# Queries projected between the score blocks, the mask in two parts, values by quarter columns, and two tiles kept on the chip, in an attention and feed-forward layer on eight cores

### What does this kernel compute?

```python
def _local_window_attn(Q, K, V):              # window 256, 64 channels per head
    ...
    sc = jnp.einsum('bhnid,bhnjd->bhnij', Qb, Kw) / np.sqrt(D).astype(np.float32)
    sc = jnp.where(mask[None, None], sc, -jnp.inf)
    p = jax.nn.softmax(sc, axis=-1)
    out = jnp.einsum('bhnij,bhnjd->bhnid', p, Vw)
...
Q = (x @ wq) ...; K = (x @ wk) ...; V = (x @ wv) ...
local = _local_window_attn(Q, K, V)
GQ = (x @ wgq) ...; GK = _pool_to_latents(x @ wgk) ...; GV = _pool_to_latents(x @ wgv) ...
rem = softmax(mask(GQ @ GK.T / sqrt(64))) @ GV, then @ r_out_w
gl = jax.nn.sigmoid(jnp.einsum('bhsd,hd->bhs', Q, gate_local_w))[..., None]
gr = jax.nn.sigmoid(jnp.einsum('bhsd,hd->bhs', Q, gate_remote_w))[..., None]
out = gl * local + gr * rem
return out.transpose(0, 2, 1, 3).reshape(Bx, Sx, D_MODEL) @ w_out
...
for blk in range(3):                          # 4-bit weights with scales, plus a rank-32 part
    y = _qlora_linear(h, ...2 * blk...)
    y = gelu(_layernorm(y, ln_gamma[blk], ln_beta[blk]))
    h = _qlora_linear(y, ...2 * blk + 1...) + h
...
x = x + _L0_attn_ref(_layernorm(x, axis=-1), ...)
x = x + _L0_ffn_ref(_layernorm(x, axis=-1), ...)      # x: (16, 2048, 1024)
```

### What was edited?

Five things. In a slot, TensorE now runs gate broadcast, key projection, output projection, values of this pair, score blocks a and b, query projection, score block c; ScalarE follows that order. VectorE masks score blocks a and b at the end of a slot and block c at the start of the next. The values' matmuls write 32 output partitions each, not 64, so there are twice as many. In the first pass each tile's turn is followed by its own latent queries; tiles 0 and 1 stay in `XT` and the others go through the space of `wv`, which is loaded after the first pass; tiles 0 and 1 are neither stored nor reloaded. In the feed-forward part VectorE empties the bank of the second product before it scales two chunks of the next step.

```diff
--- before.py
+++ after.py
@@ -162,6 +162,9 @@
         xt = lambda par, c, o=0, n=512: XT[:, par * 4096 + c * 512 + o:par * 4096 + c * 512 + o + n]
+        xl = lambda j, o, n: (XT[:, j * 4096 + o:j * 4096 + o + n] if j < 2 else
+                              WA[:, 16384 + (j % 2) * 4096 + o:16384 + (j % 2) * 4096 + o + n])
 
@@ -374,7 +377,7 @@
                     for c in range(8):
-                        mm = t.matmul(u.ap, WB[:, c * 512 + oc * 128:c * 512 + oc * 128 + 128], xt(j % 2, c),
+                        mm = t.matmul(u.ap, WB[:, c * 512 + oc * 128:c * 512 + oc * 128 + 128], xl(j, c * 512, 512),
                                       start=(c == 0), stop=(c == 7))
@@ -474,10 +477,11 @@
                 for n, (kc, q0, nq, col) in enumerate(segs):
-                    for hh in range(2):
-                        vc = A_V + vslot(j, kc) * 1024 + (2 * p + hh) * 64
-                        mm = t.matmul(UO.ap[64 * hh:64 * hh + 64, q0 * 128:(q0 + nq) * 128], a(vc, 64),
-                                      a(pb + hh * 1536 + col, nq * 128),
+                    for k in range(4):
+                        vc = A_V + vslot(j, kc) * 1024 + p * 128 + 32 * k
+                        mm = t.matmul(UO.ap[32 * k:32 * k + 32, q0 * 128:(q0 + nq) * 128], a(vc, 32),
+                                      a(pb + (k // 2) * 1536 + col, nq * 128),
                                       start=(n == 0), stop=(n == len(segs) - 1))
@@ -609,8 +613,6 @@
                 kind, p = divmod(n, 8)
-                if n == 0:
-                    t.wait_ge(ld_xt[0], 16)
                 if p == 0:
@@ -620,12 +622,8 @@
             for j in range(JS):
-                if j == 0:
-                    for n in range(4):
-                        turn(0, n)
-                if j + 1 < JS:
-                    for n in range(4):
-                        turn(j + 1, n)
+                for n in range(4):
+                    turn(j, n)
                 lat_q(j, range(4))
@@ -682,32 +680,34 @@
                         mm.then_inc(u.filled)
-                if j + 1 < NJ:
-                    t.wait_ge(ld_xt[(j + 1) % 2], 16 * ((j + 1) // 2 + 1))
+                if 1 <= j < NJ - 1:
+                    t.wait_ge(ld_xt[(j + 1) % 2], 16 * ((j + 1) // 2))
                 for p in range(8):
...
                         project("k", wk, j + 1, p)
-                        project("q", wq, j + 1, p)
                     else:
                         y1(p // 4, 2 * (p % 4))
-                        y1(p // 4, 2 * (p % 4) + 1)
-                        if p == 5:
-                            stats(0)
                     if p in (1, 5):
...
                         wout(j - 2, p)
-                    if g + 1 < 8 * NJ:
-                        scores_a(g + 1)
-                        scores_b(g + 1)
                     if p == 0:
...
                     attend(g)
+                    if g + 1 < 8 * NJ:
+                        scores_a(g + 1)
+                        scores_b(g + 1)
+                    if j + 1 < NJ:
+                        project("q", wq, j + 1, p)
+                    else:
+                        y1(p // 4, 2 * (p % 4) + 1)
+                        if p == 5:
+                            stats(0)
                     if g + 1 < 8 * NJ:
@@ -751,12 +751,11 @@
                 u = S0 if n % 2 == 0 else S1
-                if j >= 2 and n == 0:
+                if j >= 4 and n == 0:
                     s.wait_ge(pooled, j - 1)
-                    s.wait_ge(st_xt[j % 2], 16 * (j // 2))
-                xo = (j % 2) * 4096 + n * 1024
+                    s.wait_ge(st_xt[j % 2], 16 * (j // 2 - 1))
                 s.wait_ge(u.filled, u.nth["tp", j, n])
-                s.activation(XT[:, xo:xo + 1024], u.ap, AF.Identity).then_inc(u.drained)
+                s.activation(xl(j, n * 1024, 1024), u.ap, AF.Identity).then_inc(u.drained)
 
@@ -892,13 +891,11 @@
             rstd_l(0)
-            for n in range(4):
-                turned(0, n)
             for j in range(JS):
+                for n in range(4):
+                    turned(j, n)
                 if j + 1 < JS:
                     rstd_l(j + 1)
-                    for n in range(4):
-                        turned(j + 1, n)
                 lat_q_evac(j)
@@ -946,23 +943,25 @@
                         k_evac(j + 1, p)
-                        evac(junit["q", j + 1, p], ("q", j + 1, p), a(A_Q + p * 512, 512))
                     else:
...
                         y1_evac(p // 4, 2 * (p % 4))
-                        y1_evac(p // 4, 2 * (p % 4) + 1)
-                    if p in (2, 6) and j < 4:
-                        centre(2 * j + p // 4)
-                    if g + 1 < 8 * NJ:
-                        exp_a(g + 1)
-                        exp_b(g + 1)
                     if j >= 1:
...
                     s.activation(a(A_O + p * 512, 512), UO.ap, AF.Identity).then_inc(UO.drained)
+                    if g + 1 < 8 * NJ:
+                        exp_a(g + 1)
+                        exp_b(g + 1)
+                    if p in (2, 6) and j < 4:
+                        centre(2 * j + p // 4)
+                    if j + 1 < NJ:
+                        evac(junit["q", j + 1, p], ("q", j + 1, p), a(A_Q + p * 512, 512))
+                    else:
+                        y1_evac(p // 4, 2 * (p % 4) + 1)
                     if g + 1 < 8 * NJ:
@@ -1045,13 +1044,12 @@
                 T = j % JS
-                par = j % 2
                 v.wait_ge(S0.drained, S0.nth["tp", j, 2])
...
                 xp = a(L_XP, 1024).rearrange("p (c d n) -> p c d n", c=8, d=2)
-                src = XT[:, par * 4096:par * 4096 + 4096].rearrange("p (c s w) -> p c s w", c=8, w=32)
+                src = xl(j, 0, 4096).rearrange("p (c s w) -> p c s w", c=8, w=32)
                 acc = LACC.rearrange("p (c s) -> p c s", c=8)
@@ -1103,18 +1101,23 @@
 
-            def mask_a(g):
+            def mask(g, runs):
+                p3 = a(A_P + (g % 2) * 3072, 3072).rearrange("p (h c) -> p h c", h=2)
+                for lo, hi in runs:
+                    m3 = MLOC[:, lo:hi].unsqueeze(1).broadcast_to((128, 2, hi - lo))
+                    op = v.tensor_tensor(p3[:, :, lo:hi], p3[:, :, lo:hi], m3, op=ALU.mult)
+                return op
+            def mask_ab(g):
+                v.wait_ge(S0.drained, S0.nth["sa", g])
+                v.wait_ge(S1.drained, S1.nth["sb", g])
+                mask(g, [(0, 1024)] if (g // 8) % JS else [(0, 384), (768, 1024)])
+            def mask_c(g):
                 v.wait_ge(S0.drained, S0.nth["sc", g])
-                p3 = a(A_P + (g % 2) * 3072, 3072).rearrange("p (h c) -> p h c", h=2)
-                if (g // 8) % JS:
-                    m3 = MLOC.unsqueeze(1).broadcast_to((128, 2, 1536))
-                    v.tensor_tensor(p3, p3, m3, op=ALU.mult).then_inc(p_masked)
-                else:
-                    v.wait_ge(S1.drained, S1.nth["sb", g])
-                    m3 = MLOC[:, 0:384].unsqueeze(1).broadcast_to((128, 2, 384))
-                    v.tensor_tensor(p3[:, :, 0:384], p3[:, :, 0:384], m3, op=ALU.mult)
-                    m3 = MLOC[:, 768:1536].unsqueeze(1).broadcast_to((128, 2, 768))
-                    v.tensor_tensor(p3[:, :, 768:1536], p3[:, :, 768:1536], m3, op=ALU.mult).then_inc(p_masked)
+                mask(g, [(1024, 1536)]).then_inc(p_masked)
 
@@ -1135,6 +1138,11 @@
             def mix(g):
+                spread(g)
+                v.drain()
+                add_sides(g)
+            def spread(g):
                 j, p = divmod(g, 8)
@@ -1145,7 +1153,11 @@
                 v.tensor_tensor(r4, f[:, :, 1, :], r4, op=ALU.mult).then_inc(S1.drained)
-                v.drain()
+            def add_sides(g):
+                j, p = divmod(g, 8)
+                o = a(A_O + p * 512, 512)
+                r = a(A_REM + p * 512, 512)
                 v.tensor_tensor(a(A_MIX + (j % 2) * 4096 + p * 512, 512), o, r, op=ALU.add).then_inc(mixed)
@@ -1234,20 +1246,28 @@
             v.drain().then_inc(cb_done)
+            mask_ab(0)
             for j in range(NJ):
...
                     g = 8 * j + p
-                    mask_a(g)
+                    if j >= 2:
+                        spread(g - 8)
+                    mask_c(g)
+                    if j == 1:
+                        spread(g - 8)
+                    if j >= 1:
+                        v.drain()
+                        add_sides(g - 8)
                     if p % 2 == 0 and 4 * (j - 2) + p // 2 - 1 >= 0:
                         norm_a(4 * (j - 2) + p // 2 - 1)
-                    if j >= 1:
-                        mix(g - 8)
                     if p in (1, 5):
...
                         factor_a(j)
+                    if g + 1 < 8 * NJ:
+                        mask_ab(g + 1)
                     if p in (0, 4):
@@ -1343,10 +1363,10 @@
                 for oc in range(4, 8):
+                    y2_evac(sn, oc)
                     if sn + 1 < 3 * NJ:
...
```

(24 more changed lines are left out.)

### What does the profiler show before the change?

The page is one execution under the profiler, slowest core; times in us unless marked ns, Lnnn a source line. Parts: engine busy times, 40 slices in busy tenths (PEclk is TensorE's granted clock), DMA queues, the critical chain, the costliest instruction groups (busy, mean ns, idle before and its releaser), DMA issues.

```text
span 1622.8 us, 28809 instructions; the slowest of 8 cores (1614.6 to 1622.8 us)
## 1 busy us (share of the span) xinstructions
PE 1511.7 (93%) x10170; PEld 697.5 (43%) x10170; DVE 990.3 (61%) x1485; ACT 877.9 (54%) x1274; POOL 110.9 (7%) x197
## 2 busy tenths in 40 slices
PE   3889999999999999999999989989999999999998
PEld 2444443444444444444444434434444444444444
DVE  6775222334555655656566756677777676766765
ACT  2477566655555545555565455655565655555542
POOL 3130000000000000000001000111000100000000
PEclk9999999999999999999999999999999999999999
DMA  9999716211223232323664665333121212232323
GB/s 147 189 191 208 161 52 150 70 56 31 76 69 95 69 102 76 107 70 76 117 130 80 118 132 105 65 77 61 51 55 33 59 40 49 83 106 91 124 98 124
DMA packets 100571, 153.93 MB, mean 95 GB/s; under 512 B 46880, under 2 KB 58704, under 8 KB 97232
## 3 DMA queue, kind: packets, MB, share of 16 engines
q0 software_dynamic: 34384, 64.51, 22.5%
q1 hardware_dynamic: 66048, 87.57, 18.9%
HBM read 124.70 MB, written 51.90 MB: 109 GB/s over the span
## 4 chain that ended last, share of the span: by engine, by line
PE 78%; ACT 5%; issue 4%; DMA 4%; DVE 4%; DVEq 3%; POOL 0%; ACTq 0%; POOLq 0%; SPq 0%
PE ps L567 20%; PE ps L597 12%; PE ps L438 11%; PE ps L539 7%; PE ps L549 7%; PE ps L602 7%; DMA AR<-x_in 3%; ACT AR L820 3%; PE ps L361 2%; PE ps L377 2%; PE ps L450 2%; DVEq L1148 2%; PE ps L479 1%; PE ps L526 1%; PE ps L580 1%
## 5 line engine op out<-in xcount | busy, mean ns | idle before, releaser
L567 PE MATMUL ps<-WA,WB 128*128 128x512 bf16 x1024 | 229.1, 381 | 5.8 <-DVE AR L1161 3.8
L438 PE MATMUL ps<-XT,WA 128*128 128x512 bf16 x1024 | 232.1, 380 | 0.1
L820 ACT ACTIVATE AR<-ps 128x1024 bf16<-128x1024 f32 (+2 forms) x192 | 180.9, 975 | 81.3 <-PE ps L450 81.1
L852 ACT ACTIVATE AR<-ps,CB 128x512 bf16<-128x512 f32 x176 | 120.8, 686 | 177.0 <-PE ps L567 176.3
L873 ACT ACTIVATE AR<-AR,LNB,LNG 128x512 bf16<-128x512 bf16 x176 | 134.0, 806 | 97.6 <-DVE AR L1272 97.6
L567 PEld LDWEIGHTS ps<-WA,WB 128*128 128x128 bf16 x1024 | 98.4, 98 | 127.0 <-issue 13.6
L438 PEld LDWEIGHTS ps<-XT,WA 128*128 128x128 bf16 x1024 | 95.5, 98 | 120.1 <-issue 12.9
L1111 DVE TENSOR_TENSOR AR<-AR,MLOC 128x3072 bf16<-128x3072 bf16 x48 | 84.4, 1757 | 89.7 <-ACT AR L820 89.7
L1261 DVE TENSOR_TENSOR AR<-AR 128x512 bf16<-128x512 bf16 x160 | 67.8, 424 | 101.0 <-ACT AR L852 98.7
L602 PE MATMUL ps<-XT,AR 128*128 128x512 bf16 x512 | 121.0, 379 | 3.3 <-ACT AR L873 2.1
L539 PE MATMUL ps<-WA,AR 128*128 128x512 bf16 x512 | 121.1, 379 | 0.9 <-ACT AR L852 0.9
(11 more groups left out here) (167 smaller groups left out, 2001.2 us busy)
## 6 DMA issues: line engine op xcount, KB each, us to landing
AR<-scT POOLq DMA_DIRECT2D x48, 512.0 KB, 7.9
y<-AR SPq DMA_DIRECT2D x32, 512.0 KB, 3.2
AR<-x_in POOLq DMA_DIRECT2D x63, 256.0 KB, 11.5
xnT<-XT SPq DMA_DIRECT2D x8, 1024.0 KB, 11.2
remT<-AR SPq DMA_DIRECT2D x8, 1024.0 KB, 9.4
XT<-xnT SPq DMA_DIRECT2D x8, 1024.0 KB, 5.4
AR<-remT SPq DMA_DIRECT2D x64, 128.0 KB, 3.2
xn<-AR SPq DMA_DIRECT2D x32, 256.0 KB, 3.4
```

The source lines that it names most:

```text
L438: mm = t.matmul(u.ap, w(c, p * 128, 128), xt(j % 2, c), start=(c == 0), stop=(c == 7))
L567: mm = t.matmul(u.ap, wmat(2 * k3, c, oc * 128, 128), rt(tt, c), start=(c == 0), stop=(c == 7))
L820: s.activation(dst[:, :, col + lo:col + hi], src[:, :, lo:hi], AF.Exp, scale=ISQ).then_inc(u.drained)
L852: s.activation(ybuf(sn, oc * 512, 512), u.ap, AF.Identity, bias=CB[:, 8 * i + oc:8 * i + oc + 1]).then_inc(u.drained)
```

### What were the times without the change?

| | |
|---|---|
| time, median of 3 runs | 1624.99 us (1620.8 to 1625.54) |
| the profiled execution | 1624.31 us, span 1622.8 us |
| TensorE busy | 1511.7 us, 93% |
| VectorE busy | 990.3 us, 61% |
| ScalarE busy | 877.9 us, 54% |
| granted TensorE clock, by core | 0.985 to 0.993 of full speed |
| DMA | 153.93 MB, mean 95 GB/s |

### What happened to the run time?

The kernel now needs 1.6% less time.

The changed kernel takes 1598.12 us (median) against 1623.99 us for the kernel before in the same executions: a ratio of 0.9839, 95% interval 0.9812 to 0.9865, so it is 1.6% faster.

A forecast was written before the change was run, and what follows sets the result against it. The prediction took TensorE, busy for 93% of the span, to bound the kernel; its terms -15 -8 +9 -2 -6 -5 summed to -27 us, giving 1598 us, range 1582 to 1613 us.

The forecast's parts named there:

- The broadcast's wait: Local attention: TensorE's 16.7 us wait at the gate broadcast nearly gone with query projection between score blocks, -15 us.
- About 8 us of shorter waits for banks at scores and weight products: Local attention, same query move: waits for banks around weight products and scores shrink with the broadcast's, -8 us.
- Values waiting for the last part of the mask: Slots: query copy, exponential and last third of the mask must fit into one key projection before the values, +9 us.
- The slots in sum: Reordered attention slots: -15 us at the broadcast, -8 us at other banks, +9 us ahead of the values, -14 us together.
- Values by quarter columns: Values' matmuls in attention: quarter columns should stream about as well as the 24 matmuls by 32 columns, -2 us.
- The rival of the forecast: Values: 24 narrow matmuls don't overlap four at a time, +49 us over 64 slots, about 1647 us; chance of slower 0.05.
- First pass: First pass, 37.6 us of waits for normalized tiles: two stores fewer and queries behind each tile return 6 us.
- Feed-forward order: Feed-forward part: emptying the bank before scaling takes most of the 8.2 us wait at the second product, -5 us.

### Why was the prediction right, and where its terms were not?

The forecast was 1598 us (-27 us), and 1598.1 us (-26 us) was measured. The total was right, but the hit within 1 us is in part luck: the reordered slots gave less than forecast, and the narrower value matmuls and the first pass gave more.

**The main cause.** TensorE, 93% busy, sets the time, and the change took idle time out between its matmuls. By stages the parts are: the reordered slots -9 us, the first pass -8 us, the values by quarter columns -5 us once the slots are reordered, the feed-forward order about -4 us, together -26 us; the same stages of the whole change give -28.9 us, its ratio -26 us (-30 to -22). Each part was timed by itself against the kernel before except the quarter columns (value matmuls of 32 output partitions where they had 64), whose share is the difference of two kernels.

**The broadcast's wait (forecast -15 us): right.** The gate broadcast waited 16.7 us, 40 times, for ScalarE to empty a bank by an exponential. With 1.8 us of query projection between, the wait is 1.2 us. From the start of the last score block to the start of the broadcast it was 0.81 us in most slots and is 0.23 us, so the gain at this place was larger than its wait.

**About 8 us of shorter waits for banks at scores and weight products: wrong, and this is the step that failed.** The scores' waits fell by some 8 us, from 9.8 us in their two main rows to 1.6 us. The wait of the weight product (a low-rank product that needs the broadcast's bank), which the forecast put among those that shrink, rose from 6.2 to 19.4 us. The timeline of the changed kernel shows why, in a slot that has it:

```profile
717.29 1.23 DVE L1109 TENSOR_TENSOR AR<-AR,MLOC 128x2048 bf16<-128x2048 bf16 x1 [1.99 <-ACT AR L819]
...
718.43 1.22 DVE L1195 SCALAR_TENSOR_TENSOR AR<-AR 128x1024 f32<-128x1024 int8 x1
...
719.57 0.68 DVE L1154 TENSOR_TENSOR AR<-ps,AR 128x512 bf16<-128x512 f32 x1
...
720.17 0.68 DVE L1155 TENSOR_TENSOR AR<-ps,AR 128x512 bf16<-128x512 f32 x1
...
720.99 0.39 PE L514 MATMUL ps<-LALB 32*128 32x512 bf16 x2 [1.42 <-DVE AR L1155]
```

The broadcast into the bank began at 717.36 us, but VectorE still had the mask of the next pair (1.23 us) and a dequantization pass (1.22 us) before the two mixing passes that empty it. Before the change two projections, 3.63 us, stood between broadcast and weight product; now only the keys' does. The Trainium skill, "PSUM — Partial Sum Buffer", section "Engine vs sequencer instructions", says that VectorE's queue is strictly first in, first out; the trace agrees, the mixing passes start at 719.57 us, as the dequantization ends. Without the dequantization, and with all else equal, they could start at 718.43 us, 1.14 us earlier; that is an estimate from these rows, no run left it out. With the weight product put behind the output projection this wait fell to 4.1 us and the kernel took 0.9788 of the time before, some 8 us less than the changed kernel by the ratio and 9.8 us less by stages: this shows that the place of the product in the order made the wait. So the new order cost this much of what it had won.

**Values waiting for the last part of the mask (forecast +9 us): right.** The wait measured 5.8 us, 9 times. The twelve projections with the values behind them take 28.6 us in tiles 0 to 6, 2.38 us each, where one with the output projection behind it takes 1.74 us: some 8 us in all.

**The slots in sum.** The forecast had -15 -8 +9 = -14 us. With the slots alone changed, the kernel took 0.993 of the time (interval 0.9902 to 0.9958), -11 us, and -9 us by stages. Both sides of that sum were too small. From start to start over tiles 0 to 6, the scores, denominators and broadcasts took 30 us less and the projections 24 us more: 11 us ahead of the weight products, 8 us ahead of the values, and 5 us that the forecast put at nothing, because a projection with score blocks behind it takes 1.84 us and not 1.74 us.

**Values by quarter columns (forecast -2 us): mis-sized, and dependent on the order.** The group went from 0.77 to 0.66 us. Alone it gained nothing (ratio 1.0048, interval 1.0009 to 1.0087): it stood between the score blocks and the broadcast that waits for their exponential, so the wait grew by the same 0.1 us. In the new order no such wait follows and a full tile took 79.67 us instead of 80.6 us. So this part gave 3 us more than forecast, and the first pass 2 us more, where the slots gave 5 us less and the feed-forward part 1 us less. The rival of the forecast, narrow matmuls that don't overlap four at a time and +49 us, is excluded by the same 0.66 us. The Trainium skill, "TensorEngine Tiling (Array Packing)", section "Theoretical Speedup", gives up to 2 times for a dimension of at most 64 and up to 4 times for 32; the trace agrees in kind, 24 matmuls took no longer than 12 of twice the width.

**First pass (forecast -6 us): -8 us.** With this part alone the second pass began 8.0 us earlier and no later stage gave it back. The wait for normalized tiles fell from 37.6 to 21.9 us, and over half of the difference came back as waits of up to 1.8 us for ScalarE's copies. In the traces the third and fourth tiles are normalized 2 and 3 us earlier, and the last two latent projections no longer stand together behind the fourth tile's turn. The whole gain lies in the first four tiles: the product behind them starts 7.1 us earlier with this part alone, and from there to the second pass it is 185 us in both kernels. TensorE's granted clock from 20 to 100 us rose with it, from 0.88 to 0.94 (mean of the cores), between its levels of 1.2 and 2.4 GHz; by an estimate from these figures that is up to 4 to 5 us of the gain, and the forecast had no term for it. Which share is the order's, which the clock's, and which that of the 4 MB of stores and reloads saved was not separated by a run.

**Feed-forward order (forecast -5 us): about -4 us** by the last stage, -2.6 us (-4.6 to -0.7) by the ratio of that part alone. The early emptying saved 4.4 us of waits on the core read and cost 1.9 us before the last product, which the forecast left out.

### What carries over to other kernels?

When an operation moves on the bottleneck engine, list for every bank it touches how much work now stands between the fill and the next fill, and add up all that the emptying engine has queued in that stretch, its occasional passes too: here, with a 1.22 us pass in two slots of eight, the steps ahead of the weight products grew by 11 us, over a third of the 30 us that the reorder won elsewhere. A group that gets shorter right ahead of a wait on another engine gains nothing until the wait is gone, so time such parts together with the reorder, not alone. And a total that comes out right says little of its terms; stage marks over all cores resolve differences of 1 to 2 us (the last stage took 626.5 to 628.8 us in five kernels that don't differ in it), where the intervals of the ratios were 4 to 13 us wide.

### What was not expected of the hardware?

- The granted clock can fall behind a short wait. In the changed kernel TensorE stood idle 2.7 us on the core read, and the 16 matmuls behind took 5.30 us; the kernel with the slots alone stood idle 2.6 us at that place and took 3.61 us. The length of the wait doesn't decide it: it is 2.6 to 2.8 us on every core of every kernel, and the group is the longer one on 7 of 8 cores of the changed kernel, 1 of 8 of the kernel before, none with the slots alone, 3 with the quarter columns alone (5.0 to 5.3 us) and 6 with both. The slices there, with the granted clock as the third figure from the end:

```profile
955.00:960.00 5.00, 2.32 (x9) 0.91 (x9) 2.13 (x4) 2.88 (x3) 0.00 (x0) 0.88 0.41 140
960.00:965.00 5.00, 5.00 (x20) 2.05 (x19) 1.50 (x2) 0.05 (x1) 0.00 (x0) 0.78 1.17 179
```

  The means of 0.88 and 0.78 are mixtures of full speed (2.4 GHz) and half (1.2 GHz), and the 1.7 us longer group is what the stage to the fourth statistics lost (71.9 to 73.7 us). Why the clock fell after one of two equal waits stays open, and so does why it did so more often in the kernels with quarter columns.
- 24 matmuls of 32 output partitions and 128 columns followed by others 0.44 us after their start (714.31 to 714.75 us), 18 ns each, while the 24 with 128 to 384 columns took 0.66 us, 28 ns each.
